# The tile loop of all five engines written out for 32 tiles

## What was changed

`periods`, with its hardware loop, goes; `unrolled` calls the same `period` in Python for every k from 0 to 15. Every tile number and semaphore value is then a constant, and each engine's program holds all 32 tiles. No operation, buffer, order or slot is changed.

```diff
-        def periods(e, period):
-
-
-            for k in range(2):
-                period(k, 0, True, True)
-                period(k, 1, True, True)
-            with e.Fori(2, NT // 2 - 1) as k:
-                period(k, 0, True, True)
-                period(k, 1, True, True)
-            period(NT // 2 - 1, 0, True, False)
-            period(NT // 2 - 1, 1, False, False)
-
-
+        def unrolled(period):
+
+            for k in range(NT // 2):
+                period(k, 0, True, k < NT // 2 - 1)
+                period(k, 1, k < NT // 2 - 1, k < NT // 2 - 1)
...
-            periods(sp, period)
+            unrolled(period)
...
-            periods(pool, period)
+            unrolled(period)
...
-            periods(act, period)
+            unrolled(period)
...
-            periods(pe, period)
+            unrolled(period)
...
-            periods(dve, period)
+            unrolled(period)
```

## What the kernel has to compute

```python
h = relu(layernorm(x)); x = x + cheb(h, adj, theta)       # 4 Chebyshev orders, products with adj
h = relu(layernorm(x)); x = x + gcn(h, adj, kernel)       # degree-normalised adj
h = relu(layernorm(x)); x = x + attention(h, adj, beta)   # cosine logits + 10*adj, softmax
h = relu(layernorm(x)); x = x + rbf(h, adj, W1, b1, W2, b2)

def rbf(x, distances, W1, b1, W2, b2):
    e_k = exp(-10 * (distances[..., None] - centers) ** 2)     # 150 centers
    h   = softplus(e_k @ W1 + b1) - log(2)
    w_l = softplus(h @ W2 + b2) - log(2)
    return sum(x[:, :, None, :] * w_l, axis=2)
```

## The kernel as it stood

| | |
|---|---|
| time, median of 3 runs | 1409.12 us (1401.96 to 1411.13) |
| profiled execution: its own time | 1412.0 us |
| profiled execution: span | 1410.2 us, 34603 instructions |
| PE (TensorE matmul) busy | 1290.8 us, 92% |
| ACT (ScalarE) busy | 1273.5 us, 90% |
| DVE (VectorE) busy | 1238.2 us, 88% |
| POOL (GpSimd) busy | 783.4 us, 56% |
| mean granted TensorE clock | 0.949 of full speed |
| instruction DMA, q14 and q8 | 0.77 MB and 0.34 MB |

### One profiled run, no edit

How to read it: one execution, slowest core, us unless ns; L and a number is a source line. 1 busy time by engine, 2 the same in 40 slices (tenths; PEclk the granted TensorE clock), 3 DMA queues, 4 the chain that set the end, 5 groups by cost and what they waited for, 6 DMA issues and landing times.

```text
span 1410.2 us, 34603 instructions
## 1 busy us (share of the span) xinstructions
PE 1290.8 (92%) x10255; PEld 676.9 (48%) x10255; DVE 1238.2 (88%) x4996; ACT 1273.5 (90%) x1927; POOL 783.4 (56%) x1173
## 2 busy tenths in 40 slices
PE   3999999999999999999989999999999989999985
PEld 2545544544454444554545544454554445545532
DVE  6799999989889898998989989898998989989864
ACT  1599999989999898998989989899898989989994
POOL 1246666655556565564645555565565555646664
PEclk9999999989989898998989989899998989989996
DMA  2001010111100111000111001111001110001000
GB/s 65 20 28 28 9 31 28 31 31 30 31 4 26 31 30 31 8 26 27 30 31 30 12 19 30 31 30 31 4 26 31 30 31 17 18 27 30 19 12 16
DMA packets 78723, 35.90 MB, mean 25 GB/s; under 512 B 37392, under 2 KB 78352, under 8 KB 78608
## 3 DMA queue, kind: packets, MB, share of 16 engines
q1 hardware_dynamic: 78608, 34.78, 8.8%
HBM read 22.19 MB, written 12.58 MB: 25 GB/s over the span
## 4 chain that ended last, share of the span: by engine, by line
PE 52%; ACT 19%; DVE 16%; issue 12%; POOL 1%; DVEq 1%; ACTq 0%; POOLq 0%
PE ps_v L892 13%; PE ps_v L903 10%; PE ps_a L929 6%; ACT hbuf L652 5%; PE ps_arg L882 4%; PE ps_a L939 4%; ACT wbuf L657 4%; DVE t L1368 3%; DVE srt_w L1201 3%; PE ps_b L1034 2%; ACT sbuf L647 2%; PE ps_b L1053 2%; DVE srt L1194 2%; PE ps_rank L1014 2%; ACT pexp L735 2%
## 5 line engine op out<-in xcount | busy, mean ns | idle before, releaser
L647 ACT ACTIVATE sbuf<-ps_v,b1c 128x1024 f32<-128x1024 f32 x288 | 336.7, 1169 | 42.7 <-PE ps_v L892 42.7
L892 PE MATMUL ps_v<-ebuf,w1z 64*128 64x512 f32 x1152 | 353.7, 684 | 0.0
L903 PE MATMUL ps_v<-hbuf,w2bd 64*64 64x512 f32 x2304 | 326.2, 637 | 3.4 <-ACT wbuf L657 3.2
L657 ACT ACTIVATE wbuf<-ps_v 128x1024 f32<-128x1024 f32 x288 | 308.1, 1070 | 22.3 <-PE ps_v L903 22.3
L652 ACT ACTIVATE hbuf<-sbuf 128x1024 f32<-128x1024 f32 x288 | 320.3, 1112 | 0.0
L1368 DVE SCALAR_TENSOR_TENSOR t<-wbuf,einv,t 128x512 f32<-128x512 f32 x288 | 215.6, 749 | 7.6 <-DVE t L1364 6.6
L516 POOL TENSOR_TENSOR var<-var,eps 128x4 f32<-128x4 f32 x128 | 37.0, 289 | 332.0 <-DVE var L1274 332.0
L882 PEld LDWEIGHTS ps_arg<-ranked,c16s 128*128 128x128 f16 x1792 | 85.6, 100 | 236.1 <-issue 233.7
L643 ACT ACTIVATE ebuf<-ps_arg 128x512 f32<-128x512 f32 x288 | 189.2, 657 | 2.7 <-PE ps_arg L882 2.7
L559 POOL TENSOR_TENSOR prod<-t 128x256 f32<-128x256 f32 x160 | 127.5, 797 | 96.9 <-DVE t L1368 96.9
L1201 DVE MATCH_REPLACE8 srt_w<-srt,srt_w 128x128 f32<-128x128 f32 x640 | 169.3, 276 | 0.0
(11 more groups left out here) (200 smaller groups left out, 2491.4 us busy)
## 6 DMA issues: line engine op xcount, KB each, us to landing
adj_t<-in_adj SPq DMA_DIRECT2D x32, 256.0 KB, 2.9
adj_c<-in_adj SPq DMA_DIRECT2D x32, 256.0 KB, 3.4
x_t<-in_x SPq DMA_DIRECT2D x32, 128.0 KB, 2.9
x_h<-x SPq DMA_DIRECT2D x32, 128.0 KB, 1.7
x_h<-h SPq DMA_DIRECT2D x32, 128.0 KB, 1.7
out<-ofin SPq DMA_DIRECT2D x32, 128.0 KB, 2.0
c16s<-in_table SPq DMA_DIRECT2D x1, 576.0 KB, 5.7
c32s<-in_table SPq DMA_DIRECT2D x1, 387.0 KB, 6.5
```

The lines of the kernel that those rows point to most:

```text
L647: act.activation(sbuf1[q][:, :], ps_v1[:, :], ACT.Exp, bias=b1c[:, 0:1]).then_inc(s1_done, 1)
L657: act.activation(wbuf[q][:, :], ps_v2[:, :], ACT.Exp).then_inc(w_done, 1)
L892: m = pe.matmul(ps_v1[:, 512 * i:512 * i + 512], w1z[k, i, :], e_of(u)[k, :], start=True, stop=True)
L903: m = pe.matmul(ps_v2[o, 512 * e:512 * e + 512], w2bd[k, k], hbuf[q][k, 512 * i:512 * i + 512], start=True, stop=True)
```

## On the chip

Change in run time: -4.6%.

The changed kernel takes 1344.11 us (median of 4 runs, 1342.47 to 1344.37) against 1409.68 us (median of 4, 1401.96 to 1411.13) for the kernel before: a ratio of 0.9543, 95% interval 0.9507 to 0.9579, so 4.6% faster.

The account below looks back on a forecast made before the run. Bound: the steady pace of a tile through TensorE, ScalarE and VectorE, plus a bump at the loop's back edge every two tiles. From 1409.1 us, removing twelve edges (69.5 us) leaves 1339.6; predicted 1340 us, range 1331 to 1354.

Parts of the forecast that it names:

- The back edge of the loop: Where the loop branches back, once every two tiles: store spacing 45.54 us against 39.75 inside a pass, 5.8 us more.
- register-valued waits: Waits on register values in looped code: claimed to cost nothing that shows, 39.75 us a tile against 39.80 written out.
- VectorE's pause at the edge: VectorE idle 1.57 us on "issue" just before the next tile's layer-norm sum; the other engines run dry behind it.
- Most of the 5.8 us: Behind each back edge: mostly work at half TensorE clock (0.50) with PE fully busy; the pause itself the smaller part.
- the strongest way to a slower kernel: Fetching four times the instruction text pauses engines every tile, 5.8 us each: about 1479 us; slower by over 1% given 0.03.
- the time of the last tiles: The end of the kernel: the last tiles were claimed to stay as they were, like prologue and arithmetic.
- the gain of 69.5 us: Twelve back edges removed over 24 tiles between two stores: 1023.96 us becomes 954.5 at 39.77 us a tile.
- The start: Ahead of the steady tiles: loop entry was said to give at most another microsecond, and the prologue to stay.

## Review

### Why the prediction was right, and where its sum was off

The forecast was 1340 us in a range of 1331 to 1354, against 1344.11 measured. Its steps, one by one:

**The back edge of the loop, and not the looped code, was said to be the cost. Right.** In the kernel before, tiles left 39.8 us apart inside a pass and 45.5 us apart across a back edge; written out, all the steady tiles leave 39.8 us apart. Twelve back edges at 5.8 us are 69.3 us of the 24 tiles between two stores that can be compared (1023.96 to 954.68 us). That register-valued waits cost nothing was right too: with four engines still looping on registers the kernel took 1342.96 us.

**The prediction saw VectorE's pause at the edge, but counted the back edges of all five loops as one. The main cause is narrower: it is VectorE's back edge alone.** With VectorE written out and the other four looped the kernel took 1342.96 us; with VectorE looped and the other four written out, 1410.61 us. VectorE stood idle at each of its twelve back edges, 19.6 us in all, waiting for nothing that the profile shows, right ahead of the operation that opens the next tile's chain for ScalarE and TensorE. What VectorE waits for is only partly shown: its loop moved 40 more packets on an instruction queue than the same code written out. Why VectorE alone pauses stays open: a pass of its loop holds more operations than one of ScalarE or GpSimd (4996 / 32 x 2 = 312, against 120 and 73), but one of TensorE holds more still (641 matmuls), and TensorE's loop cost nothing that can be seen. The Trainium skill, page "Runtime: NRT & Kernel Launch", section "Instruction fetch mechanics", says that a taken branch whose target is not in the engine's small instruction buffer forces a fetch before execution can go on; the 40 extra packets and the 1.6 us pause agree with that, but no run here told the fetch from the branch itself.

**Most of the 5.8 us was put down to TensorE at half clock, the pause being the smaller part. Right.** TensorE's wait for VectorE's count grew from 0.76 to 2.51 us, and the granted clock then stood at 0.50, the lower level (1.2 GHz of 2.4), for about 10 us. With ten useless matmuls in that wait and the loops left as they were, the pauses stayed (19.0 us in twelve), the clock behind them stayed at 1.00, and the kernel took 1368.06 us instead of 1409.57 (the median of twelve more runs of the kernel before). So by this run 41.5 of the 65.5 us were the clock and about 24 the pauses themselves; by the spacings, of 5.8 us at a back edge 3.7 and 2.1. The reverse agrees on which is the larger: with everything written out and a 1.67 us operation of no use put on VectorE at twelve of these places, the kernel took 1398.07 us, and a spacing grew by 5.6 us where the clock fell in full and by 1.4 where it did not. That puts the clock at 4.2 and the pause at 1.4; why the pause alone costs 0.7 us more in the one run than in the other is not shown.

**That instruction text, four times as long and never reused, would stall the engines in every tile was named as the strongest way to a slower kernel. It did not happen.** The bytes on the two instruction queues rose from 1.11 to 2.02 MB, and no steady tile took more than 39.8 us.

**The sum was 4.5 us too low, and two of its terms were mis-sized.** First, it took the time of the last tiles to stay as it was: from the store of the 29th tile (at 1314.13 us before and 1243.52 after) to the end the kernel took 2.5 us longer. While the pipeline drains TensorE has gaps of its own, and the clock fell for longer than in the kernel before; two 10 us windows of this stretch, counted from that store, read in the kernel before

```profile
1370.00:1380.00 10.00, 8.04 (x42) 2.88 (x42) 3.51 (x5) 9.24 (x14) 8.12 (x10) 0.83 0.00 0
1380.00:1390.00 10.00, 8.62 (x76) 4.36 (x74) 7.18 (x14) 9.35 (x14) 3.32 (x6) 1.00 0.01 2
```

and after

```profile
1299.30:1309.30 10.00, 8.25 (x37) 3.16 (x37) 4.26 (x4) 8.89 (x14) 7.40 (x10) 0.69 0.01 2
1309.30:1319.30 10.00, 9.16 (x66) 4.40 (x65) 5.47 (x10) 7.63 (x11) 3.19 (x6) 0.80 0.00 0
```

where the third figure from the end is the clock. That this is the cause is argued from such readings: of the four runs of the changed kernel the one with a mean clock of 0.992 took 1342.47 us, the three with 0.989 took 1343.96 to 1344.37. Second, the gain of 69.5 us was read from a profiled execution of 1412.0 us and taken off the median of 1409.1, 2.9 us less; executions of the kernel before are not alike. Its twelve further runs lay between 1401.68 us (mean granted clock 0.957) and 1411.53 us (0.949), and the shorter ones had the higher clock. The profiled execution was one of the long ones. From its own 1412.0 us, less 70.6 (the twelve edges and the start) and plus 2.5, come the 1343.9 us that the profiled execution after took. The start, which the sum left out, gave 1.3 us the other way, so a part of the two errors was cancelled by luck.

### What to carry to other kernels

Look at a hardware loop's back edge engine by engine, for an "issue" wait that comes once a pass ahead of an operation others depend on; writing out the program of that one engine may give all that writing out everything gives: here it took 1342.96 us against 1344.11. Where TensorE stands behind such a wait, look at the granted clock after it: a pause of under 2 us cost 5.8, most of it because TensorE then worked at half clock for some 10 us. If the pause itself cannot go, matmuls of no use in the gap can pay, here 41.5 us of 1409; where there was no pause to fill they cost 0.7 us.

### What the runs showed of the hardware that was not expected

The same gap on TensorE need not lower its clock. With everything written out and a useless operation put on VectorE at twelve like places, TensorE waited 2.34 or 2.35 us at each; behind two of these waits the clock stayed at 1.00, behind eight it stood at 0.50 for about 10 us, and behind two for about 7. In the kernel before, the twelve waits were 2.44 to 2.77 us, and the clock fell behind every one. The nine runs of the kernel with the useless operation spread from 1393.51 to 1402.93 us, the shortest at a mean clock of 0.963 and the longest at 0.954. So, going by the mean clocks, how many of such gaps meet a fall differs between executions, and a price read from one profile holds only for executions with that clock.

A loop can move more instruction bytes than the same code written out: 0.99 MB against 0.66 MB on one queue, with VectorE's program the only difference. The other four engines together are the other case: with VectorE written out, writing out theirs too raised the two queues from 0.78 to 2.02 MB, and their loops had cost no time that can be seen.
